# A graph network on one core: where VectorE adds the single extra columns of the mean layers

## The diff under test

Before, 16 extra columns (four batches of four) are added behind each of the first 34 quads, which lie in the first half of 36; after, eight (two batches) behind each of the first 68 of 72 quads. The extras are counted on their own (`extras_left`), since `n[1]` counts the adds of the dense halves as well. The number of adds and their values are the same.

```diff
+            extras_left = [DENSE]
+
             def add_extras(k):
                 after_adds()
-                for d in range(n[1], min(n[1] + k, DENSE), QUAD):
+                done = DENSE - extras_left[0]
+                extras_left[0] -= k
+                for d in range(done, done + k, QUAD):
                     windows = window_at(DVE, d, QUAD)
                     for j in range(QUAD):
                         after_extra()
...
             for q in range(RUN_QUADS):
                 if q == half_quads:
-                    while n[1] < DENSE:
-                        add_extras(EXTRAS_A_QUAD)
                     add_half(0)
...
-                if n[1] < DENSE:
-                    add_extras(2 * EXTRAS_A_QUAD)
+                if extras_left[0]:
+                    add_extras(min(EXTRAS_A_QUAD, extras_left[0]))
```

## The computation

```python
def sage_conv(h, Wl, b, Wr):
    agg = jax.ops.segment_sum(h[src], dst, num_segments=n) * inv_deg
    return agg @ Wl + b + h @ Wr
h = jax.nn.relu(sage_conv(x, W_l0, b0, W_r0))
h = jax.nn.relu(sage_conv(h, W_l1, b1, W_r1))
return sage_conv(h, W_l2, b2, W_r2)
```

## Where the time went without the edit

| what | value |
|---|---|
| time, median of 3 | 8284.95 us (8279.71 to 8290.1) |
| profiled execution: its own time, its span | 8278.28 us, 8276.5 us |
| loop of the quads, first window add of the first mean layer | 5531.1 us |
| the last of the third mean layer | 7055.0 us |
| TensorE matmul busy over the span | 5720.9 us (69%) |
| VectorE busy | 5184.9 us (63%) |
| GpSimd busy | 5354.2 us (65%) |

### One profiled run, no edit

One profiled execution on the slowest core, in us unless ns is written; L12 is line 12 of the kernel. 1 busy time (PEld: TensorE's weight loads), 2 busy tenths in 40 slices (PEclk: granted clock), 3 DMA queues, 4 the chain that ended last, 5 costly groups with the idle time before them and its releaser, 6 DMA issues. The chain is left out here.

```text
span 8276.5 us, 147926 instructions
## 1 busy us (share of the span) xinstructions
PE 5720.9 (69%) x30723; PEld 4280.7 (52%) x30724; DVE 5184.9 (63%) x23379; ACT 2132.0 (26%) x5908; POOL 5354.2 (65%) x5581
## 2 busy tenths in 40 slices
PE   4344457766777767776777666556987978888887
PEld 3333335655655666655666511234654645666665
DVE  5666674766664667656666787614354443788887
ACT  1000022111111111111111165802322323455554
POOL 5777736777737777647777467754545456477775
PEclk6555567888887888877888888878998989899988
DMA  9422215777656777646766500044654555222222
GB/s 297 116 52 52 52 31 170 208 206 206 205 157 185 206 208 207 199 145 203 205 205 207 158 1 1 16 98 124 178 147 143 171 150 168 64 55 55 55 54 53
DMA packets 842334, 1120.90 MB, mean 135 GB/s; under 512 B 141840, under 2 KB 599632, under 8 KB 841840
## 3 DMA queue, kind: packets, MB, share of 16 engines
q1 hardware_dynamic: 604384, 612.52, 24.3%
q0 software_dynamic: 218112, 493.75, 22.5%
q10 hardware_dynamic: 19344, 9.64, 0.4%
HBM read 853.75 MB, written 261.69 MB: 135 GB/s over the span
## 5 line engine op out<-in xcount | busy, mean ns | idle before, releaser
L447 POOL DMA_INDIRECT G<-table_kv,idx x2496 | 2380.2, 954 | 1163.3 <-issue 756.6
L1009 DVE SCALAR_TENSOR_TENSOR sums<-ramp,place,bank 128x128 f32<-128x128 f32 x2496 | 720.7, 343 | 999.6 <-PE bank L956 800.8
L1517 POOL DMA_INDIRECT G<-table_h,src_idx x864 | 821.7, 951 | 766.8 <-PE bank L1539 404.9
L956 PE MATMUL bank<-qT,slab 128*128 x4992 | 921.3, 343 | 165.4 <-issue 143.6
L947 PE MATMUL bank<-ident,G 128*128 128x128 f32 x2496 | 620.1, 335 | 597.4 <-DMA G<-table_kv,idx 590.9
L447 POOL DMA_INDIRECT G<-table_h,idx x832 | 831.0, 999 | 292.5 <-issue 223.6
L447 POOL DMA_INDIRECT G<-table_gated,idx x832 | 795.3, 956 | 325.5 <-issue 247.0
L930 ACT COPY slab<-bank 128x512 f32<-128x512 f32 x624 | 364.9, 585 | 2487.2 <-PE bank L947 2486.5
L475 DVE TENSOR_SCALAR OH<-ramp,place,weight 128x128 f32<-128x128 f32 x2496 | 883.2, 357 | 156.3 <-issue 81.0
L492 PE MATMUL bank<-OH,sums 128*128 128x128 f32 x4992 | 859.8, 327 | 146.8 <-DVE sums L484 91.5
L956 PEld LDWEIGHTS bank<-qT,slab 128*128 128x128 f32 x4992 | 815.9, 248 | 259.1 <-issue 258.9
(11 more groups left out here) (296 smaller groups left out, 9005.7 us busy)
## 6 DMA issues: line engine op xcount, KB each, us to landing
stash<-G SPq DMA_DIRECT2D x312, 512.0 KB
sums<-stash SPq DMA_DIRECT2D x624, 256.0 KB
slab<-adjacency SPq DMA_DIRECT2D x294, 522.5 KB, 3.9
adjacency<-same SPq DMA_DIRECT2D x49, 1184.0 KB, 14.0
G<-table_kv,idx POOLq DMA_INDIRECT x2496
slab<-adjacency SPq DMA_DIRECT2D x48, 408.0 KB, 3.9
table_kv<-G SPq DMA_DIRECT2D x72, 256.0 KB, 2.9
G<-table_h,src_idx POOLq DMA_INDIRECT x864
```

The lines of the kernel that those rows point to most:

```text
L447: pool.indirect_dma_start(G[:, s, 0:width], None, tab, bass.IndirectOffsetOnAxis(ap=idx[:, s:s + 1], axis=0)).then_inc(c_gather[s].sem, 16)
L956: ins = pe.matmul(bank[2 + q % 2][:, (s % QUAD) * P:(s % QUAD + 1) * P], KT[:, s, :], w, start=True, stop=True)
L1009: ins = dve.scalar_tensor_tensor(scratch[:, s % QUAD, :], ramp[:], place[:, bass.ds(t * SLOTS + s, 1)], bank[2 + q % 2][:, (s % QUAD) * P: ...
L1517: pool.indirect_dma_start(G[:, s, 0:D], None, table[l], bass.IndirectOffsetOnAxis(ap=src_idx[:, DENSE + t:DENSE + t + 1], axis=0)).then_in ...
```

## Expected

VectorE was taken to bound the first half, GpSimd the second and, after the change, both. Per layer 92 us gained less 10 and 4 gives 78, 234 in three: 8285 - 234 = 8051 us, range 8010 to 8110.

## On the chip

Faster: a run takes 3.2% less time than it did.

The kernel after takes 8020.48 us (median; 8018.9 to 8026.27) against 8282.33 us before (8278.1 to 8290.1): a ratio of 0.9684, with a 95% interval of 0.9667 to 0.9701, so 262 us or 3.2% faster. The time was forecast at 8051 us, 234 us faster.

A forecast was written before the change was run, and what follows sets the result against it.

The forecast's parts named there:

- The first half was paced by VectorE: Mean layers' loop, first half: VectorE's adds and four batches of extras take 7.72 us a quad, and TensorE waits.
- The gain of a first half, 34 x (7.72 - 5.0) = 92 us: First half of each mean layer: 34 quads fall from VectorE's 7.72 us to GpSimd's 5.0, 92 us gained.
- GpSimd sets the pace of the second half: Mean layers' second half, before the change: GpSimd issues one gather in 1.25 us, so 5.0 us a quad.
- Eight extras make VectorE just shorter than GpSimd, so GpSimd takes over: Quads with eight extras: VectorE needs 4.96 us, just under GpSimd's 5.0, so the first half falls to GpSimd's pace.
- Taken back, 14 us a layer: Loss set against each layer's 92 us gain: 10 us for the gathers' lead, 4 for extras ahead of the flush.
- the lost lead of the gathers: Second half: it lived on gathers up to four quads ahead while VectorE lagged; loss up to 20 us, put at 10.
- extras ahead of the flush: Second half: eight extras stand ahead of the half's flush, three engines near one pace with little slack; put at 4 us.
- The doubt that extras beside unbroken gathers would be slow: Both halves: extras twice as slow, 7.7 us a quad again, 275 us added, 8560 us; chance of slower 0.02.

## Looking back

### Why the gain came, and where the forecast was off

**The main cause.** In each first half VectorE's serial chain behind a gathered quad, four window adds and sixteen single columns, took 7.72 us, longer than anything else in the loop, and TensorE and GpSimd waited for it. Eight columns moved to quads of the second half, where VectorE had idled 113.4 us of the first layer's 174.4 waiting for TensorE. The cycle fell to 4.99 us and the three first halves together from 807.0 to 542.0 us, while the second halves grew from 528.5 to 542.2 us: 251.4 us gained in the loops. With all the columns put into the second half instead, the kernel took 0.9994 of the time before, with halves of 164.1 and 278.2 us in the first layer: it is the length of the chain behind a quad that counts, not the half in which it stands.

**The first half was paced by VectorE: right.** By the number of columns behind a quad, the first layer's first half took 268.6 us (16, behind 34 of 36 quads), 230.9 (12), 180.2 (8), 165.4 (4) and 163.9 (none). From 12 to 8 a batch of four costs 50.7 / 36 = 1.41 us, near the 1.38 read from the trace before. From 4 to none the whole half changes by 1.5 us. A batch costs its full price while VectorE's cycle is the longest one, and next to nothing below that.

**The gain of a first half, 34 x (7.72 - 5.0) = 92 us: nearly right.** It was 88.3, 88.9 and 87.9 us in the three layers. The sum left out that quads 34 and 35, which had no extras before, have eight after.

**"GpSimd sets the pace of the second half": wrong.** This step failed. The forecast took a saturated GpSimd, one gather in 1.25 us, for the engine that paces, though it knew of a lead of up to four gathered quads and put 10 us on its loss. The window of the second half before (busy of PE, PEld, DVE, ACT, POOL) shows that it was not:

```profile
5840.00:5960.00 120.00, 117.67 (x731) 76.04 (x730) 30.01 (x104) 47.69 (x125) 90.74 (x97) 1.00 0.72 210
```

VectorE adds 104 windows, 26 quads, in these 120 us, 4.62 us a quad, while GpSimd issues 97 gathers, 24 quads. So the loop outran the gathers and used up their lead (16 slots, four quads), and TensorE, busy 117.67 of 120, set the pace. Its own work is 49 dense steps of 2.67 us and 36 quads of 0.9 us, as the run without extras shows them, 163 us a half; with the extras and half of the gathers left out, the two halves of the first layer took 326.6. In the whole of this second half before, TensorE's matmuls waited only 2.9 us for gathered rows, all of it in the last 70 us, when the lead was gone.

**"Eight extras make VectorE just shorter than GpSimd, so GpSimd takes over": wrong too, at little cost.** Without the extras the loop of the first layer took 343.4 us, with half of the gathers left out 358.1, with both left out 326.6, and the kernel after takes 358.6. So VectorE holds the kernel after at about 358, the gathers come next at 343 (four of the 72 quads are gathered ahead, 68 x 5.0 = 340), and TensorE last at 327. In the forecast the first two stood at 4.96 and 5.0 us a quad, so that it did not matter for the sum which was taken. That the wrong engine gave the right time was luck; whoever sped up the gathers next would gain nothing, as the run with half of them shows.

**Taken back, 14 us a layer: too much.** The forecast put 10 us on the lost lead of the gathers and 4 on extras ahead of the flush, VectorE's adds of the dense half. The second halves grew by 4.0, 5.7 and 4.0 us. What they lost is VectorE's longer cycle: in the first layer the thirty steps from quad 38 to quad 68 (counted from 0) took 150.7 us after, 5.02 a quad, and 137.6 before, 4.59, when TensorE paced them. Most of these 13.1 us came back in the last three steps, whose quads have no extras behind them. TensorE had these quads ready, and VectorE added them in 5.6 us where it had taken 14.2; its timeline after:

```profile
5880.21 1.55 DVE L1601 TENSOR_TENSOR sums<-sums,bank 128x128 f32 x4 [0.45 <-DVE sums L1571]
5882.08 1.55 DVE L1601 TENSOR_TENSOR sums<-sums,bank 128x128 f32 x4 [0.32 <-DVE sums L1601]
5883.94 1.55 DVE L1601 TENSOR_TENSOR sums<-sums,bank 128x128 f32 x4 [0.32 <-DVE sums L1601]
5885.81 1.55 DVE L1601 TENSOR_TENSOR sums<-sums,bank 128x128 f32 x4 [0.32 <-DVE sums L1601]
```

In the other two layers the thirty steps took 13.6 and 13.7 us more, the last three 9.3 and 9.4 less. This term was mis-sized by 9.5 us a layer, the gain of the first half by 4 the other way: 78 us a layer were foreseen, 84 measured. A further 6.6 us of the spans' difference lies outside the loops and is not explained by the change.

**The doubt that extras beside unbroken gathers would be slow: not borne out.** VectorE's cycle was 4.99 us beside 16 gathers in 20 us and 4.95 beside half as many.

The Trainium skill, Perfetto Trace Analysis, section Identifying the Most-Contended Engine, names the engine with the highest occupancy as the one to optimize first, and for VectorE and GpSimd goes by their share of busy time. This case's measurement decides otherwise: in the first half before, VectorE was busy 9.42 us of 20 (47%) and GpSimd 10.77 (54%), and it was VectorE's chain, with its gaps of 0.35 to 0.52 us between dependent adds, that held GpSimd and TensorE. The section Optimization Strategy there says that a kernel with several regimes may gain from interleaving them; here the trace agrees: with the columns spread over both halves the three loops took 251.4 us less.

### What to carry to other kernels

Add up the cycle of a serial chain from start to start, gaps with it, and compare it with the cycles of the other engines: an engine that is half busy can set the pace when each of its instructions waits for the one before. Work that one stretch can't hide should be spread to where that engine waits for others; it is free up to the next engine's cycle and costs its full price above. And an engine that never pauses is not thereby the one that paces: where it works off a lead, count how many units it delivers and how many are used in the same window.

### What the runs showed of the hardware

- An add of one column is no small thing in a chain: 159 ns busy (median; the add of 128 columns has 289), about 0.29 us from start to start (four in 1.03 us), and 0.35 us more before each batch of four. The Trainium skill, Perfetto Trace Analysis, section Optimizing Scalar/DVE Operations, states an overhead of each VectorE instruction of about 60 ns on SBUF, and about twice that as profiled latency, and advises grouping; the trace agrees in direction, 159 ns for one column and 289 for 128, though the longer add also reads one of its inputs from PSUM.
- TensorE's granted clock followed the waits. It stood at 0.83 to 0.92, between its two levels of 1.2 and 2.4 GHz, in most windows of the first half before, where TensorE idled between quads, and at 1.00 (2.4 GHz) in most of the second; with all extras in the second half it was the other way round, 1.00 and 0.81. After an idle stretch ten dense matmuls took 3.54 us where they took 1.94 elsewhere in the same window; VectorE's chain shows no wait for TensorE there, so the loop lost nothing by it.
